# Clearing a 6 MB accumulator in a two-layer graph network: one GpSimd fill against ScalarE copies spread over the opening

**Profiler page.** One profiled execution on the slowest core, in us unless ns is written; L12 is line 12 of the kernel. 1 busy time (PEld: TensorE's weight loads), 2 busy tenths in 40 slices (PEclk: granted clock), 3 DMA queues, 4 the chain that ended last, 5 costly groups with the idle time before them and its releaser, 6 DMA issues.

```text
span 1886.1 us, 40274 instructions
## 1 busy us (share of the span) xinstructions
PE 1711.2 (91%) x12057; PEld 1351.6 (72%) x12057; DVE 1461.6 (77%) x4431; ACT 947.1 (50%) x1676; POOL 1355.2 (72%) x1361
## 2 busy tenths in 40 slices
PE   5799999999999989888989799999998799999975
PEld 5578877777777777777778666677777576677765
DVE  6888877777777778777877777778999777779835
ACT  1355555555555556566657645454433444554412
POOL 5677777777777777777777477777776677777771
PEclk8799999999999999999999899999999899999988
DMA  6444545444454456566557433333335333334463
GB/s 161 136 131 136 138 136 129 130 132 127 129 135 128 130 161 186 164 181 186 173 170 201 138 87 94 95 100 95 109 109 168 100 96 99 100 96 110 109 173 110
DMA packets 183511, 249.17 MB, mean 132 GB/s; under 512 B 32701, under 2 KB 109458, under 8 KB 183322
## 3 DMA queue, kind: packets, MB, share of 16 engines
q1 hardware_dynamic: 140826, 159.95, 29.3%
q0 software_dynamic: 42496, 87.12, 17.8%
HBM read 214.18 MB, written 32.76 MB: 131 GB/s over the span
## 4 chain that ended last, share of the span: by engine, by line
PE 47%; POOL 19%; DVE 17%; issue 12%; DVEq 3%; ACT 1%; DMA 1%; SPq 0%; ACTq 0%
POOL rows L655 19%; PE bank L1276 17%; PE bank L1070 8%; PE bank L1261 6%; PE bank L1116 3%; PE bank L1110 3%; PE bank L1103 3%; DVE OD L1511 2%; DVE OS L1505 2%; PE bank L1024 2%; DVEq L1454 1%; DVE efT L1601 1%; DVE rank L1488 1%; PE bank L1095 1%; DVE sums L1462 1%
## 5 line engine op out<-in xcount | busy, mean ns | idle before, releaser
L655 POOL DMA_INDIRECT rows<-table,src_idx x1328 | 1329.9, 1001 | 477.8 <-issue 387.8
L904 ACT CAST abuf<-bank 128x444 bf16<-128x444 f32 (+3 forms) x686 | 306.2, 534 | 327.6 <-PE bank L1261 323.0
L1276 PE MATMUL bank<-abuf,x 128*128 128x444 bf16 (+3 forms) x1372 | 365.1, 348 | 0.0
L734 ACT ACTIVATE msg<-msg 128x512 f32<-128x512 f32 x196 | 123.8, 632 | 404.5 <-DVE msg L1594 404.2
L1511 DVE TENSOR_SCALAR OD<-iota_w,perm_dst 128x68 f16<-128x68 f16 (+15 forms) x1568 | 303.4, 282 | 0.0
L1116 PEld LDWEIGHTS bank<-wn,efT 128*128 128x128 f32 x1568 | 208.2, 193 | 95.1 <-issue 94.7
L741 ACT ACTIVATE tw<-tsb,cols 128x512 f32<-128x512 f32 x196 | 258.3, 1318 | 0.1
L1505 DVE TENSOR_TENSOR OS<-iota,perm_lo 128x1024 f16<-128x1024 f16 x216 | 198.5, 947 | 71.2 <-PE bank L1261 70.6
L1594 DVE TENSOR_TENSOR msg<-bank,rows 128x512 f32<-128x512 f32 x196 | 134.6, 687 | 143.9 <-PE bank L1116 97.1
L1276 PE MATMUL bank<-abuf,x3l 128*128 128x444 bf16 (+3 forms) x686 | 238.3, 347 | 0.0
L1110 PE MATMUL bank<-h,we 128*128 128x512 f32 x392 | 205.5, 606 | 31.0 <-DVE efT L1601 30.0
(11 more groups left out here) (175 smaller groups left out, 2427.8 us busy)
## 6 DMA issues: line engine op xcount, KB each, us to landing
tsb<-in_edge_weight SPq DMA_DIRECT2D x196, 256.0 KB
ea<-in_edge_attr SPq DMA_DIRECT2D x196, 128.0 KB
rows<-table,src_idx POOLq DMA_INDIRECT x1328
onehot<-kept_onehots SPq DMA_DIRECT2D x68, 256.0 KB, 2.8
dst_abs<-kept_onehots SPq DMA_DIRECT2D x68, 256.0 KB
kept_onehots<-onehot SPq DMA_DIRECT2D x38, 256.0 KB
kept_onehots<-dst_abs SPq DMA_DIRECT2D x38, 256.0 KB
table<-done_rows SPq DMA_DIRECT2D x19, 448.0 KB, 3.9
```

Of the source, the lines that this page charges most:

```text
L655: nc.gpsimd.indirect_dma_start(rows[:, u, j, :], None, table[ph][:, :], bass.IndirectOffsetOnAxis(ap=src_idx[:, g * TPG + j:g * TPG + j + ...
L904: last = nc.scalar.copy(abuf[:, n % 2, k, 0:WIDTH[p]], tile_banks[k][:, 0:WIDTH[p]])
L1276: last = nc.tensor.matmul(B[6 + p % 2][:, 0:WIDTH[p]], x3[:, t, part, :] if part < 2 else x3l[:, t, :], abuf[:, n % 2, k, 0:WIDTH[p]], sta ...
```

**Starting point.**

| what | before |
|---|---|
| median of three runs | 1886.36 us (1886.04 to 1888.36) |
| profiled execution, its own time | 1887.81 us |
| span of the profile | 1886.1 us |
| granted TensorE clock, mean | 0.973 |
| busy: PE, DVE, ACT, POOL | 1711.2, 1461.6, 947.1, 1355.2 us |
| 0 to 12 us: DVE, ACT, POOL busy; clock | 0.02, 4.16, 11.08 us; 1.00 |
| 12 to 24 us: PE, DVE, ACT, POOL busy; clock | 1.52, 11.21, 0.97, 10.31 us; 0.64 |
| 24 to 36 us: PE, DVE, ACT, POOL busy; clock | 11.89, 8.20, 2.90, 0.61 us; 0.79 |
| 36 to 48 us: PE, DVE, ACT, POOL busy; clock | 8.39, 11.76, 0.97, 3.38 us; 1.00 |

**Reference program.**

```python
ef  = relu(edge_attr @ We1 + be1) @ We2 + be2
ef  = ef * sigmoid(edge_weight[:, None] @ Wt + bt)
msg = relu(concat([x[src], ef], 1) @ Wn1 + bn1) @ Wn2 + bn2
x   = layernorm(x + segment_sum(msg, dst) + x)
deg = segment_sum(1, dst);  inv = 1 / max(deg, 1)
r   = relu((segment_sum(x[src], dst) * inv) @ Wr0 + br0 + x @ Wo0)
r   = (segment_sum(r[src], dst) * inv) @ Wr1 + br1 + r @ Wo1
out = layernorm(x + r)
```

**Modification.** GpSimd's fill of `sums` goes. ScalarE writes the same zeros by copies of a zero column, broadcast: one part of 3584 columns ahead of its first table copy, and one part of 1792 columns behind each table copy of chunks 2 to 6. Its loop over chunks is unrolled for that. GpSimd fills the zero column (one element a partition) as its first instruction. VectorE's wait on `zeroed` asks for all six parts.

```diff
+        zero_c = sb("zero_c", [P, 1])
@@ gpsimd
+            nc.gpsimd.memset(zero_c[:, :], 0.0).then_inc(s["zero_source"], 1)
             nc.gpsimd.memset(dst_i[:, 1, :], N).then_inc(s["edge_pads"], 1)
...
-            nc.gpsimd.memset(sums[:, :, :], 0.0).then_inc(s["zeroed"], 1)
@@ scalar
+            all_sums = sums[:, :, :].rearrange("p a n -> p (a n)")
+
+            def clear_sums(a, b):
+
+                nc.scalar.copy(all_sums[:, a:b], zero_c[:, :].to_broadcast((P, b - a))).then_inc(s["zeroed"], 1)
+
+            act.wait_ge(s["zero_source"], 1)
+            clear_sums(0, 2 * NP - 2 * (NCH - 2) * CN)
             turn(0, 0, 0)
             turn(0, 1, 1)
             act.wait_ge(s["src_in"], 64)
             nc.scalar.copy(src_g[:, :, :], src_i[:, :, :]).then_inc(s["src_cast"], 1)
-            with act.Fori(1, NCH // 2) as i:
-                for u in range(2):
-                    turn(0, 2 * i + u, u)
-            turn(0, NCH - 1, 0)
+            for c in range(2, NCH):
+                turn(0, c, c % 2)
+                clear_sums(2 * NP - 2 * (NCH - c) * CN, 2 * NP - 2 * (NCH - c - 1) * CN)
@@ vector
-            dve.wait_ge(s["zeroed"], 1)
+            dve.wait_ge(s["zeroed"], 1 + NCH - 2)
```

More of the change, by code:

```diff
@@ L255, in gnn_program @@
             "build_consts", "pool_lists", "list_masks", "list_bits", "dst_copied", "counted", "cells_done", "summed", "over2_done", "over2_turned",
-            "oh_mask", "masks_done", "ranked", "run_done", "slots_done", "unit_done", "perm_out", "tile_masks", "tiles_done", "tiles_out",
+            "oh_mask", "zero_source", "masks_done", "ranked", "run_done", "slots_done", "unit_done", "perm_out", "tile_masks", "tiles_done", "tiles_out",
             "x3_hi", "x3_rest", "x3_mid", "x3_done", "dense_unit", "dense_added")}
```

**After the run.** Change in run time: -0.55%.

The kernel with the change took 1876.87 us (median of five runs, 1871.86 to 1880.26), against 1886.04 us for the kernel before beside it (1885.19 to 1888.36). The ratio is 0.9945 with a 95% interval of [0.9929, 0.9962]: 9.2 us, or about 0.5%, faster. The profiled execution took 1874.88 us, with a span of 1873.2 us (1886.1 before) and a mean granted clock of 0.980 (0.973 before).

What follows compares the result with a forecast made beforehand. The prediction took the opening's single chain of waits, running through VectorE's cast, as the bound: 9.3 + 2.2 - 1.0, about 10.5 us, so 1886.4 - 10.5 = 1876 us. The range, given without numbers, covers more queue take-back and different later transfer collisions.

Steps and rivals of the forecast that it cites:

- The cast is held up, not slow by itself: VectorE's destination-list cast in the opening: held up by GpSimd's fill; without it 0.6 to 1.1 us, 9.0 to 9.5 us off.
- TensorE comes back faster from the shorter gap: Opening, TensorE's product and turn after the idle gap: most of 2.4 us should go, entered in the sum as 2.2 us.
- The store queue takes back 1 us: Opening: the queue that stores the table and loads weights, now asked earlier, may take back about 1 us.
- ScalarE's clears stay off the chain: Clears on ScalarE: 3.7 us before the first table copy, 1.9 behind later ones; a copy perhaps 0.2 us late, off the chain.
- The phases behind the opening only start earlier: Everything after the opening: should only start earlier; no term of its own in the sum.

**Why the prediction was right, and which term was off.**

The prediction said 1876 us, 10.5 us faster; 1876.87 us was measured, 9.2 us or 0.5% under the kernel before (ratio 0.9945 [0.9929, 0.9962]).

**The main cause.** GpSimd's fill of the sums held up VectorE's int32-to-f32 cast of the destination list, the first work of the opening's chain on VectorE. The cast took 10.10 us beside the fill and 0.69 us without it. Its end moved from 22.86 to 13.59 us, and the first gather from 51.63 to 42.19 us. With the fill left on GpSimd as it was, but started behind the cast, the kernel gave the same ratio, 0.9945 [0.9926, 0.9964]. What counts is that the two do not meet; ScalarE's part is only one way to that.

**Step by step.**

- The cast is held up, not slow by itself; without the fill it takes 0.6 to 1.1 us and 9.0 to 9.5 us come off. Right: 0.69 us, 9.41 us shorter. The hint was the end of the cast 0.55 us behind the fill's end. The page "SBUF — State Buffer" of the Trainium skill, section "Who interferes with whom", says that VectorE shares one pair of ports with GpSimd, that a cast in the two-port mode needs that pair, and that the one who comes second is blocked fully; it also says that reductions do not need the pair. This case agrees: the cast lost the whole overlap, while reductions beside the same fill took 1.21 us as without it. The trace does not show in which mode the cast ran.
- TensorE comes back faster from the shorter gap, worth 2.2 us. Right in size on TensorE itself, but almost none of it reached the end of the opening, as the next step shows. Product and turn took 1.80 and 0.93 us in place of 3.33 and 1.70. The third product ended 11.4 us earlier (17.14 + 1.80 against 28.34 + 2.03 us), where the first bias addition had started 9.26 us earlier (13.63 against 22.89), so 2.2 us were gained between them. The rows before:

```profile
22.89 1.16 DVE L1322 TENSOR_TENSOR done_rows<-bank,bias_rows 128x512 f32<-128x512 f32 x2
...
28.34 2.03 PE L952 MATMUL bank<-wn,fm 128*128 128x128 f32 x14
...
33.69 1.16 DVE L1322 TENSOR_TENSOR done_rows<-bank,bias_rows 128x512 f32<-128x512 f32 x2 [0.27 <-PE bank L952]
```

  and after:

```profile
17.14 1.80 PE L960 MATMUL bank<-wn,fm 128*128 128x128 f32 x14
...
24.25 1.16 DVE L1330 TENSOR_TENSOR done_rows<-bank,bias_rows 128x512 f32<-128x512 f32 x2 [0.33 <-PE bank L960]
```

  Before, TensorE was idle for 10.5 us and its granted clock was 0.50 from 16 to 26 us, the level of 1.2 GHz; after, with a gap of 0.9 us, it was 1.00, the level of 2.4 GHz. The page "TensorE: Matmul & The Clock Gate" of the Trainium skill, section "Part 1: The HAM clock gate", says that a gate passes half or all of the clock's pulses by how busy TensorE has been; this trace agrees, with the turn at 1.70 us behind the long gap and 0.93 us behind the short one.
- The store queue takes back 1 us. This term was undersized: it took back 2.0 us, all but 0.2 us of what the warm TensorE had gained. The third bias addition writes the buffer that the first store reads, and stood 2.99 us for it; what had been 11.4 us ahead was 9.44 us ahead from the fourth addition on (24.25 against 33.69 us). Before, the first store was issued at 24.07 us into DMA engines that had been nearly idle since 18 us. Pulled forward, it ran into the loads of x and of weights: the DMA share of 12 to 24 us went from 0.58 to 1.00. With the store issued ahead of the weight loads, 2.94 us earlier, it landed only 0.96 us earlier, so the transfers already under way did most of the delaying. I had looked at the order of the queue and not at how full the DMA engines were. Nor are the two terms a sum: the third bias addition waits for the later of TensorE and the store. With the fill left on GpSimd in seven pieces, each waiting for the one before, TensorE came back slow (2.59 and 1.70 us for product and turn), and the addition still started at 21.15 us, behind the store, against 21.57 with the change.
- ScalarE's clears stay off the chain. Right. They took 3.18 and 1.70 us, a little under the 3.7 and 1.9 us of the estimate. ScalarE after the change, its first clear and the rows from 17 to 26 us:

```profile
2.09 3.18 ACT L714 COPY sums<-zero_c 128x3584 f32<-128x3584 f32 x1
...
17.92 1.70 ACT L714 COPY sums<-zero_c 128x1792 f32<-128x1792 f32 x1
19.74 0.97 ACT L707 COPY fm<-bank 128x512 f32<-128x512 f32 x2
20.59 1.70 ACT L714 COPY sums<-zero_c 128x1792 f32<-128x1792 f32 x1
25.01 0.97 ACT L707 COPY fm<-bank 128x512 f32<-128x512 f32 x2 [2.72 <-PE bank L941]
```

  The tightest place is the table copy at 19.74 us: the clear ahead of it was done at 19.62, and TensorE's turn ended at 19.70. The copy followed the turn, not the clear.
- The phases behind the opening only start earlier. Right within the noise: from the first gather to the end 1834.5 us before and 1831.0 after in the profiled runs. The difference of 3.5 us is smaller than the 8.4 us between the runs of the changed kernel. It does not hang on the opening: with the fill cut into seven back-to-back pieces, and an opening as long as before, this part took 1831.3 us. I did not find what makes it vary. The median gained 9.2 us, close to the 9.44 us of the opening.

The sum came out as 9.3 + 2.2 - 2.0, with 1 us more taken back than forecast: 10.5 us forecast, 9.44 us seen in the opening.

**What to carry to other kernels.**

When an instruction takes many times what its size needs, look at what the other engines ran in that time: a cast that ends half a microsecond behind a GpSimd fill was waiting for it. The simplest cure is order: start the fill when no such VectorE cast is due, or break it with real waits. Here the cast that was held up reads and writes SBUF; bias additions and casts that read a PSUM bank, and reductions, ran beside the fill at their usual times. And when a chain is pulled forward by 9 us, look at how busy the DMA engines are where it lands; here that took back 2 us, and a faster TensorE ahead of the same wait gained next to nothing.

**What the runs showed of the hardware that was not expected.**

Cutting the fill into seven pieces of 1.59 us did not let the cast in: it took 10.67 us and ended behind the seventh. With a wait between the pieces, and so a gap of 0.05 us behind the first, it took 1.48 us and ended 0.5 us behind the first. In these runs GpSimd kept the cast out for as long as its next fill was at hand, and gave way in the first gap. The Trainium skill's page "SBUF — State Buffer", section "Who interferes with whom", has the pair held for the whole of an instruction; here the measurement decides, and the hold lasted over a run of seven. Whether that comes from the ports or from the way GpSimd's instructions follow each other was not tried; back to back their spans overlap a little, 7 x 1.59 = 11.1 us of work in 10.79 us.

The other way round the price was small: the piece that followed the gap and had to wait for the cast took 2.02 us in place of 1.59.
